# Chunk loads three blocks ahead, keys and batch 0's fetch moved into the expert blocks, and the experts and the feed-forward part in one program

## What was changed

The chunk buffer has four slots instead of two, and the chunk for block g + 3 is loaded in block g. The context is cut and the keys of batch b are made in blocks 29 to 38 and at their end. The rows of `y_scratch` from block 29 on are filled early, in the graph-attention part. The routing also yields the highest block that holds a row of batch 0; GpSimd waits for that block's store alone, fetches the eight tiles of batch 0, and multiplies and adds the first row of each pair itself. The two program blocks are one, so that no engine waits for the others between them; what they share (keys, chunk buffers, small tiles) is allocated outside both.

```diff
+                blank = outer["route"]["y_dram"][FILLED * P:REAL * P, :]
+                sp.dma_start(blank, dram["x"].rearrange("b p t d -> (b p t) d")[0:(REAL - FILLED) * P, :]
+                             ).then_inc(outer["blank"], 16)
...
+        dve.tensor_scalar(rt["last_block"][:, :], self.last[0:1, :], float(FILLED - 1), None, ALU.max)
...
-                def load_chunk(g, j, i):
-                    c = (j + 1) % 2
-                    sp.wait_ge(pre_lo, g)
-                    sp.dma_start(pre_raw[:, c, :], chunk(dram["ffn"], i + (j + 1) // 4, (j + 1) % 4)
-                                 ).then_inc(pre_ld[c], 16)
+            def load_chunk(g, j, i):
+                c = (j + 3) % 4
+                sp.wait_ge(pre_lo, g)
+                sp.dma_start(pre_raw[:, c, :], chunk(dram["ffn"], i + (j + 3) // 4, c)).then_inc(pre_ld[c], 16)
...
+            for c in range(3):
+                sp.dma_start(pre_raw[:, c, :], chunk(dram["ffn"], 0, c)).then_inc(pre_ld[c], 16)
...
+        CUT, MAKE, TURN = {29: 0, 30: 1, 31: 2, 32: 3}, {30: 0, 34: 1, 36: 2, 38: 3}, {31: 0, 35: 1, 37: 2}
...
+                product(GATE, k, w, 0).then_inc(gate_done, 1)
+                turn_hidden(g - 1, 1 - k)
+                for b in at_key(g, MAKE):
+                    key_product(b)
+                for b in at_key(g, TURN):
+                    key_turn(b)
+                product(UP, k, w, 1).then_inc(up_done, 1)
+                if not is_last(g):
+                    for b in at_key(g, MAKE):
+                        pe.wait_ge(kvT_made, b + 1)
+                    for b in at_key(g, TURN):
+                        pe.wait_ge(kv_lo_done, b + 1)
+                    turn_rows((j + 2) % 4, i + (j + 2) // 4 + 1)
+                down(g - 1, 1 - k, last)
...
+            last = pool.value_load(rt["last_block"][0:1, 0:1], min_val=FILLED - 1, max_val=REAL - 1)
+            for k, count in ((0, 16 * (last >> 1) + 32), (1, 16 * ((last + 1) >> 1) + 16)):
+                pool.wait_ge(stored[k], count)
+                pool.tensor_tensor(rt["hold"][:, k:k + 1], ident[:, 0:1], ident[:, 0:1], ALU.mult)
+            for k in range(2):
+                for t in range(TB):
+                    j = 2 * t + k
+                    pool.indirect_dma_start(out=early["pair"][j], out_offset=None, in_=rt["y_dram"],
+                                            in_offset=bass.IndirectOffsetOnAxis(ap=rt["slot"][:, j:j + 1], axis=0)
+                                            ).then_inc(early["fetched"][j], 16)
+            for t in range(TB):
+                row = early["pair"][2 * t]
+                pool.wait_ge(early["fetched"][2 * t], 16)
+                pool.tensor_tensor(row, row, rt["weight"][:, t, 0:1].broadcast_to([P, N]), ALU.mult
+                                   ).then_inc(early["scaled"], 1)
+                pool.wait_ge(early["scaled"], t + 1)
+                pool.tensor_tensor(X[:, t, :], X[:, t, :], row, ALU.add).then_inc(early["added"], 1)
...
-        key_product(0)
-        key_turn(0)
-        key_product(1)
-        key_turn(1)
-        key_product(2)
-        key_turn(2)
         turn(0, 0)
-        key_product(3)
+        turn(0, 1)
+        pe.wait_ge(e["y_done"], REAL + 2)
+        turn(0, 2)
+        turn(0, 3)
         context(0)
         similar(0)
-        key_turn(3)
-        turn(0, 1)
         context(1)
         similar(1)
...
+            with nc.Block() as block:
+                @block.sync
+                def _(sp):
+                    moe_sync(sp)
+                    ffn_sync(sp)
...
```

More of the change, by code:

```diff
@@ L336, in __init__ @@
         self.number = sb("number", [P, 1])
+        self.last = sb("last", [P, 1])
         self.at2b = sb("at2b", [P, 2, J], BF16)
@@ L1470, in moe @@
         down_done = sem("m_down_done")
[L1471 to L1472 removed]
+        early = outer["early"]
+        y_done = early["y_done"] = sem("m_y_done")
+        stored = early["stored"] = [sem(f"m_stored{k}") for k in range(2)]
         gu_lo, dn_lo = sem("m_gu_lo"), sem("m_dn_lo")
[L1474 to L1476 removed]
+        keys, first_key = outer["keys"], outer["first_key"]
+        pre, pre_raw = outer["pre"], outer["pre_raw"]
+        kd_lo, kvT_done, kvT_made, kvT_hi_done, kvT_lo_done, kv_turned, kv_hi_done = (
+            sem("kv_" + n) for n in ("lo", "T_done", "T_made", "T_hi_done", "T_lo_done", "turned", "hi_done"))
+        kv_lo_done = early["kv_lo_done"]
+        pre_ld, pre_kept = ([sem(f"m_pre_{name}{k}") for k in range(n)] for name, n in (("ld", 4), ("kept", 2)))
         pre_hi, pre_lo = sem("m_pre_hi"), sem("m_pre_lo")
@@ L1509, in chunk_pair, with kvT, key, at_key @@
             return store[at].rearrange("o p s n -> (o p) s n")[:, :, CW * (j % 2):CW * (j % 2) + CW]
+        def kvT(b):
+            return kd["c_raw"][:, N * b:N * b + N]
+        def key(b, part):
+            return first_key[:, part, :] if b == 0 else keys[("hi", "lo")[part]][:, b - 1, :]
+        CUT, MAKE, TURN = {29: 0, 30: 1, 31: 2, 32: 3}, {30: 0, 34: 1, 36: 2, 38: 3}, {31: 0, 35: 1, 37: 2}
+        def at_key(g, table):
+            return (table[g],) if isinstance(g, int) and g in table else ()
@@ new lines, in moe_scalar, with act_silu, hidden_hi, rows_hi @@
+        def moe_scalar(act):
+            def act_silu(g, k):
+                act.wait_ge(gate_done, g + 1)
+                act.activation(sg[:, k, :], GATE[k], ACT.Silu).then_inc(silu, 1)
+            def hidden_hi(g, k):
+                act.wait_ge(h_turned, g + 1)
+                act.copy(hT_hi[:, k, :, :], HB.rearrange("p (r n) -> p r n", r=RE)).then_inc(h_hi_done, 1)
+            def rows_hi(g, k):
+                act.wait_ge(x_turned, g + 1)
+                act.copy(xT_hi[:, k, :, :], XB.rearrange("p (d n) -> p d n", d=DC)).then_inc(x_hi_done, 1)
+            def result(g, k, stores):
+                act.wait_ge(down_done, g + 1)
+                act.wait_ge(stored[k], 16 * stores)
+                act.copy(y[:, k, :], ACC[k]).then_inc(y_done, 1)
+            def split(e1, at, ds):
+                act.wait_ge(ld_gu, 16 * DC * e1 + 16 * DC)
+                for d in ds:
+                    act.copy(rt["gu_w_hi"][:, at, d], rt["raw_gu"][:, d].unsqueeze(1)).then_inc(gu_hi, 1)
+            def body(g, j, i):
+                k = (j + 1) % 2
+                entry = table(act, g)
+                act_silu(g, k)
+                hidden_hi(g - 1, 1 - k)
+                for b in at_key(g, MAKE):
+                    kvT_hi(b)
+                for b in at_key(g, TURN):
+                    kv_hi(b)
+                with act.If((entry & NEXT) != 0):
+                    split(number(entry), other(entry), (0, 1))
+                if not is_last(g):
+                    rows_hi(g + 1, 1 - k)
+                with act.If((entry & NEXT) != 0):
+                    split(number(entry), other(entry), (2, 3))
+                result(g - 1, 1 - k, 2 * i + j // 2 + 1)
+                if not isinstance(g, int) or g <= CHUNKS:
+                    chunk_hi(j, i)
+                for b in at_key(g, CUT):
+                    if b == 0:
+                        act.wait_ge(kd["loaded"], 48)
+                        act.copy(kd["wk_hi"][:, :], kd["wk_raw"][:, :]).then_inc(kd["hi"], 1)
+                    s = slice(N * b, N * b + N)
+                    act.copy(kd["c_hi"][:, s], kd["c_raw"][:, s]).then_inc(kd["hi"], 1)
+            def kvT_hi(b):
+                if b >= 1:
+                    for k in range(2):
+                        act.wait_ge(pre_kept[k], 16 * (1 + CHUNKS // 2))
+                act.wait_ge(kvT_made, b + 1)
+                act.copy(key(b, 0)[:, 0:N], kvT(b)).then_inc(kvT_hi_done, 1)
+            def kv_hi(b):
+                act.wait_ge(kv_turned, b + 1)
+                act.copy(key(b, 0)[:, N:2 * N], XB).then_inc(kv_hi_done, 1)
+            def chunk_hi(j, i):
+                act.wait_ge(pre_ld[j], 16 * i + 16)
+                act.wait_ge(pre_kept[j % 2], 32 * i + 16 * (j // 2) + 16)
+                act.copy(pre[:, j % 2, 0, :], pre_raw[:, j, :]).then_inc(pre_hi, 1)
+            act.sem_inc(y_done, 2)
+            split(0, slice(0, 1), range(DC))
+            rows_hi(0, 0)
+            act.wait_ge(ld_dn, 16 * RE)
+            act.copy(rt["dn_w_hi"][:, 0], rt["raw_dn"]).then_inc(dn_hi, 1)
+            act_silu(0, 0)
+            rows_hi(1, 1)
+            split(1, slice(1, 2), range(DC))
+            pipeline(act, body)
+            hidden_hi(REAL - 1, 0)
+            kv_hi(B - 1)
+            result(REAL - 1, 0, (REAL - 1) // 2 + 1)
@@ L1981, with __init__ @@
     HN = N // 2
-    def __init__(self, sb, outer, dram, hid):
+    def __init__(self, sb, outer, hid, o_parts):
         self.X, self.ident, self.negh, self.rt = (outer[k] for k in ("X", "ident", "negh", "route"))
-        self.keys, self.u, self.later, self.dram, sem, ps = (outer["keys"], outer["units"], outer["later"], dram,
-                                                             outer["sem"], outer["ps"])
```

(253 more changed lines are left out.)

894 lines of the change are left out of this document (317 added, 577 removed).

## What the kernel has to compute

```python
def reference(x, ctx_512, ...):                       # x: [4, 512, 512]
    x = x + _L0_xattn_ref(ctx_512, _layernorm(x), ...)         # two graph-attention layers
    x = x + _L0_ffn_ref(_layernorm(x), ...)                    # 8 experts, 2 per token
    x = x + _L1_xattn_ref(_layernorm(x), ctx_512, W_k, ...)    # attention on projected keys
    x = x + _L1_ffn_ref(_layernorm(x), w_gate, w_up, w_down)   # gated, 2 of 4 kept
    return x

# experts: eo = down(silu(x g) * (x u)), g, u: 512 x 352, down: 352 x 512; out = sum over the 2 chosen of tw * eo
# attention: kv = ctx @ W_k.T + b_k; out = p @ kv; sim = out @ kv.T; layernorm over j; softmax (added to x)
# feed-forward: silu(x w_gate) * (x w_up), 2048 wide, keep the 2 largest of each 4, then @ w_down
```

## The kernel as it stood

| what | value |
|---|---|
| device time, median of 3 (lowest, highest) | 1101.19 us (1099.19, 1102.49) |
| profiled execution, its own time | 1097.86 us |
| span of its trace | 1096.2 us |
| TensorE busy | 969.3 us (88%) |
| VectorE busy | 644.6 us (59%) |
| ScalarE busy | 389.6 us (36%) |
| GpSimd busy | 319.1 us (29%) |
| mean DMA rate | 175 GB/s |
| mean granted clock of TensorE | 0.938 |

### Profiler output for the unedited kernel

How to read it: one execution, slowest core, us unless ns; L and a number is a source line. 1 busy time by engine, 2 the same in 40 slices (tenths; PEclk the granted TensorE clock), 3 DMA queues, 4 the chain that set the end, 5 groups by cost and what they waited for, 6 DMA issues and landing times.

```text
span 1096.2 us, 15574 instructions
## 1 busy us (share of the span) xinstructions
PE 969.3 (88%) x4627; PEld 809.3 (74%) x4628; DVE 644.6 (59%) x1439; ACT 389.6 (36%) x682; POOL 319.1 (29%) x399
## 2 busy tenths in 40 slices
PE   4996539889987979944799999999999999999997
PEld 3883338778877879823678888888888888888886
DVE  7996734232223332268479586785876858664446
ACT  4876235343433443323134242242332333221221
POOL 0465025444444444043303132031320411101120
PEclk8998759999988989957799999999999999999999
DMA  8268148877777776152447445275344572445751
GB/s 330 70 145 211 39 147 293 279 274 239 240 269 249 244 244 217 39 183 90 142 153 230 154 116 176 93 240 182 96 144 145 193 229 77 122 148 158 226 139 54
DMA packets 72788, 192.33 MB, mean 175 GB/s; under 512 B 8144, under 2 KB 8272, under 8 KB 71568
## 3 DMA queue, kind: packets, MB, share of 16 engines
q0 software_dynamic: 36784, 104.62, 31.6%
q1 hardware_dynamic: 35936, 86.88, 22.6%
HBM read 143.49 MB, written 47.98 MB: 175 GB/s over the span
## 4 chain that ended last, share of the span: by engine, by line
PE 49%; DVE 5%; ACT 1%; DMA 1%; issue 0%; POOL 0%; DVEq 0%; POOLq 0%
PE ps L78 16%; PE ps L79 16%; PE ps L80 16%; PE ps L1862 1%; DVE raw L2541 1%; DMA moe_rows<-y_scratch,slot 1%; DVE f_hid L2557 1%; DVE f_stats L2217 0%; PE ps L2091 0%; DVE f_x_lo L2231 0%; DVE x L2576 0%; DVE x L2259 0%; DVE x L2207 0%; DVE kv_c_lo L2569 0%; ACT f_x_hi L2157 0%
## 5 line engine op out<-in xcount | busy, mean ns | idle before, releaser
L78 PE MATMUL ps<-f_x_lo,f_w 128*128 128x512 f32 (+1 forms) x520 | 204.6, 393 | 4.7 <-DVE f_x_lo L2231 2.8
L79 PE MATMUL ps<-f_x_hi,f_w 128*128 128x512 f32 (+1 forms) x520 | 203.5, 391 | 0.0
L80 PE MATMUL ps<-f_x_hi,f_w 128*128 128x512 f32 (+1 forms) x520 | 203.4, 391 | 0.0
L1428 ACT ACTIVATE moe_rows<-ps 128x512 f32<-128x512 f32 x64 | 38.2, 598 | 227.9 <-PE ps L80 227.9
L78 PEld LDWEIGHTS ps<-f_x_lo,f_w 128*128 128x128 f32 x520 | 99.2, 191 | 26.5 <-DVE f_x_lo L2231 4.3
L1434 DVE TENSOR_TENSOR f_hid<-moe_rows,ps 128x512 f32<-128x512 f32 x64 | 43.9, 686 | 126.2 <-PE ps L80 118.6
L1729 DVE TENSOR_TENSOR m_hT_lo<-ps,m_hT_hi 128x384 fp32r<-128x384 f32 x39 | 21.7, 557 | 162.6 <-ACT m_hT_hi L1663 162.6
L78 PE MATMUL ps<-gu_w_lo,m_xT_hi 128*128 (+1 forms) x312 | 107.9, 346 | 7.9 <-issue 4.0
L80 PEld LDWEIGHTS ps<-f_x_hi,f_w 128*128 128x128 f32 x520 | 99.3, 191 | 20.3
L79 PEld LDWEIGHTS ps<-f_x_hi,f_w 128*128 128x128 f32 x520 | 99.4, 191 | 19.8
L78 PE MATMUL ps<-f_w,kv_c_hi 128*128 128x512 f32 x256 | 102.3, 400 | 2.3 <-DVE x L2576 2.3
(11 more groups left out here) (340 smaller groups left out, 1945.5 us busy)
## 6 DMA issues: line engine op xcount, KB each, us to landing
f_w<-w_scratch POOLq DMA_DIRECT2D x52, 1024.0 KB, 5.7
f_w<-w_scratch POOLq DMA_DIRECT2D x52, 512.0 KB, 5.2
w_scratch<-m_pre SPq DMA_DIRECT2D x32, 768.0 KB, 4.8
m_pre_raw<-in_ffn SPq DMA_DIRECT2D x32, 384.0 KB, 3.5
raw<-in_moe_gu SPq DMA_DIRECT2D x32, 352.0 KB, 4.2
y_scratch<-m_y SPq DMA_DIRECT2D x39, 256.0 KB, 2.2
raw<-in_moe_dn SPq DMA_DIRECT2D x24, 256.0 KB, 4.2
x<-in_x SPq DMA_DIRECT2D x4, 1024.0 KB, 12.3
```

Of the source, the lines that this page charges most:

```text
L78: eng.matmul(out, lhs_hi, rhs_lo, start=start, stop=False)
L79: eng.matmul(out, lhs_lo, rhs_hi, start=False, stop=False)
L80: return eng.matmul(out, lhs_hi, rhs_hi, start=False, stop=stop)
L1428: act.activation(sg[:, k % 2, :], self.gate_bank(n, r), ACT.Silu).then_inc(self.silu, 1)
```

## Timing with the edit

New time over old: 0.9647, so faster.

| what | before | after |
|---|---|---|
| device time, median of 4 (lowest, highest) | 1100.93 us (1099.19, 1102.49) | 1062.15 us (1060.45, 1063.45) |
| ratio, 95% interval | | 0.9647 [0.9625, 0.9670] |
| span of the trace | 1096.2 us | 1061.5 us |
| copy of block 28's result (blocks counted from 0) | 402.1 us | 374.5 us |
| copy of the last block's result | 466.2 us | 454.8 us |

The kernel is 3.5% faster. The span is 34.7 us shorter, all of it before the first feed-forward product: at block 28 the changed kernel was 27.6 us ahead (402.1 - 374.5), at the last block only 11.4 us (466.2 - 454.8), and between the last block and the first product it won 23.3 more (61.7 against 38.4).

The account below looks back on a forecast made before the run. The prediction saw TensorE losing time in two stretches, the expert blocks (waits behind weight loads) and the transition to the feed-forward part. It summed 1101 - 28 - 22 + 6 = 1057 us, with 1043 to 1074 holding 8 times in 10.

Parts of the forecast that it names:

- The chunk loads, 28 us: Expert blocks: chunks issued three blocks ahead ride over the weight-load bursts, winning 28 us of the 42 lost.
- part of the loss would stay: Expert blocks: waits for chunk stores or gathers keep a part of the 42 us lost; 28 us are won.
- The rate needed to win all of it: Expert blocks: 64.79 MB must pass in some 215 us, over 300 GB/s where 259 were the mean.
- The transition, 22 us: Expert to feed-forward part: fetch, half the adds, key work and program-block gap leave; about 61 us becomes 39, 22 less.
- the 5.97 us of the chain: Transition: batch 0's fetch was first on the chain of waits, 5.97 us from 473.30, and leaves it.
- The 6 us for the keys between the blocks' products: Expert blocks: four keys between expert products cost 5 us of products and transposes and 1 us of waits.
- The early fill of the result scratch: Graph-attention part: the early fill of 2.6 MB delays only the first arguments, which have slack.
- The feed-forward units unchanged: Feed-forward part: its units were said to be unchanged by the change.

## Afterwards

### Why the prediction was right in the large, and wrong on what the moved work costs

The prediction forecast 1057 us by three terms: 28 us less in the expert blocks, 22 us less in the transition to the feed-forward part, 6 us more for the keys between the blocks' products. Measured were 1062.15 us against 1100.93, so the forecast was 5 us too low. The main cause of the gain is shown: chunks loaded three blocks ahead took away ScalarE's seven waits behind the expert weights in the sync engine's queue, 35.0 us in all, and with the loads put back to one block ahead alone the kernel took 1091.15 us, 0.9937 of before instead of 0.9647.

- **The chunk loads, 28 us: right.** The changed kernel led by 27.6 us at block 28, and the loads put back moved the last result copy by 29.1 us. These are differences of single traces, and kernels with the same loads reached block 28 between 373.0 and 377.4 us, so the agreement to a microsecond is partly luck. It was also right that part of the loss would stay: ScalarE waits 11.9 us in five waits for chunk stores, which still stand behind the weights. The rate needed to win all of it, over 300 GB/s, wasn't reached as a mean; it was 282 from 175 to 400 us. The Trainium skill says in DMA: Bandwidth & Descriptors, "Issuing engines are not separate DMA queues", that transfers started by ScalarE, the sync engine or GpSimd all run on the same 16 DMA engines and interleave. The trace agrees: the DMA engines were at full share (1.01) from 365 to 370 us, at 390 GB/s, while the sync engine's and GpSimd's transfers ran side by side.

- **The transition, 22 us: right, 23.3 measured.** Its parts can't be summed: the fetch put behind the last store lengthens the transition by 21.8 us, the keys made behind the blocks one after the other by 18.4 and a border between two program blocks by 3.6, 43.8 in all. Two reasons are likely: in the kernel before, these waits overlapped, and the single changes don't restore its arrangement. No run undid two of them together. The prediction counted of the fetch only the 5.97 us of the chain; in the new form it also carries GpSimd's scaling and adding, about 10.5 us, which hide behind the blocks as well.

- **The 6 us for the keys between the blocks' products: the step that failed, 16.1 measured.** The forecast priced their products at 5 us and their waits at 1 us, and gave the early fetch no cost at all. From block 28's result copy to the last one 64.2 us went by before and 80.3 after. With the fetch put behind the last store it was 73.2 us. So keys and context cuts cost 9.0 us and the fetch 7.1.

The products themselves cost about what was forecast: a later block with a key's products took 7.40 us and one with its transposes 7.11, against 6.69, which makes 4.4 us for four keys (an estimate from these blocks). What was priced too low is the waiting. The dearest block is 29, 11.0 us instead of 6.8, and holds the first key's products. The changed kernel's timeline, 365 to 387 us:

```profile
374.96 0.84 ACT L1777 CAST pre<-pre_raw 128x768 fp32r<-128x768 f32 x1
...
375.70 0.30 ACT L1759 CAST kv_wk_hi<-kv_wk_raw 128x128 fp32r<-128x128 f32 x1
...
375.88 1.81 POOL L1596 TENSOR_TENSOR pre<-pre_raw,pre 128x768 fp32r<-128x768 f32 x1
...
376.03 1.82 DVE L1833 TENSOR_TENSOR kv_wk_lo<-kv_wk_raw,kv_wk_hi 128x128 fp32r<-128x128 f32 x1 [3.32 <-ACT kv_wk_hi L1759]
...
377.78 0.68 DVE L1837 TENSOR_TENSOR kv_c_lo<-kv_c_raw,kv_c_hi 128x512 fp32r<-128x512 f32 x1
...
378.51 0.50 PE L79 MATMUL ps<-kv_c_lo,kv_wk_hi 128*128 128x512 f32 x1 [1.80 <-DVE kv_c_lo L1837]
```

ScalarE's cut of the key weights follows the chunk's. VectorE's remainder of them, a tile of 128x128, took 1.82 us beside GpSimd's remainder of the chunk, and the context's remainder stood behind it. TensorE waited 1.8 us for the context's remainder, and after this its clock fell. The same kernel by windows (busy us and instructions of each engine, then granted clock, DMA share and GB/s):

```profile
378.00:381.00 3.00, 2.49 (x8) 2.25 (x9) 1.67 (x3) 0.42 (x1) 1.50 (x2) 0.67 0.99 270
```

A mean clock of 0.67 is a part of the stretch at 1.2 GHz instead of 2.4. Other runs part the two costs. With the fetches spaced out TensorE waited the same 1.8 us at this place, but its granted clock stayed at 1.00, and the block took 9.5 us. With the same cuts but the key's products behind the blocks it took 7.0 us. That ScalarE had waited 3.2 us for a chunk store in the block before is not the cause: with the loads one block ahead it had not, and the block took 11.0 us all the same.

The 7.1 us of the fetch are one stop. GpSimd issued eight indexed fetches without a break from 418.1 to 427.9 us (its timeline, 417 to 430 us):

```profile
418.11 0.98 POOL L1623 DMA_INDIRECT raw<-y_scratch,slot  x1
...
426.94 0.95 POOL L1623 DMA_INDIRECT raw<-y_scratch,slot  x1 [0.30 <-issue]
427.92 1.05 POOL L1629 TENSOR_TENSOR raw<-raw,weight 128x512 f32<-128x512 f32 x1
```

ScalarE did nothing from 422.7 to 428.0 us, though the gate products that it was to take had ended by 424.1. It went on 0.1 us after the last fetch. With the fetches two at a time, or with plain transfers of the same size, there is no such stop; without the keys it is shorter (9.9 us between the result copies instead of 14.1). That the stop in this block needs the run of indexed fetches is shown. That such a run is enough anywhere is not. In the kernel before, the same eight were issued without a break from 473.3 to 484.0 us, the fifth at 478.8, and ScalarE started four instructions beside the first five, each as soon as VectorE or TensorE let it (its timeline, 466 to 490 us):

```profile
475.08 0.62 ACT L2139 CAST f_w<-f_kvT 128x512 fp32r<-128x512 f32 x1 [8.25 <-DVE f_kvT L2193]
476.25 0.59 ACT L2143 CAST f_w<-ps 128x512 fp32r<-128x512 f32 x1 [0.55 <-PE ps L2081]
478.32 0.62 ACT L2139 CAST f_k_hi<-f_kvT 128x512 fp32r<-128x512 f32 x1 [1.48 <-DVE f_kvT L2193]
479.50 0.59 ACT L2143 CAST f_k_hi<-ps 128x512 fp32r<-128x512 f32 x1 [0.55 <-PE ps L2081]
```

In the expert block it already stood still at that point of the run: the gate products were ready beside the fifth fetch. In the kernel before nothing was due on ScalarE beside the last three. What else it takes, and by which way the fetches reach ScalarE, stays open.

One lead, which no run tested: ScalarE had taken the branches over the two weight cuts some microseconds before. The Trainium skill says in Runtime: NRT & Kernel Launch, "Instruction fetch mechanics", that a taken branch whose target lies outside the current pages "forces a DMA fetch of the target page before execution can continue". The trace speaks against it: the instruction queues moved nothing from 418 to 432 us, the same branches cost nothing when the fetches were spaced, and there is no branch before the second pause, of 1.0 us between the gate's activation and the next cut.

- **The early fill of the result scratch: right.** The argument store that it precedes was issued at 25.48 us (25.63 before), and the first result copy came at 171.2 us (171.1 before).

- **The feed-forward units unchanged: right.** From their first product to the end it took 568.3 us, 568.2 before.

So the traces give 27.6 + 23.3 - 16.1 = 34.8 us, where the forecast was 28 + 22 - 6 = 44. The medians differ by 38.8, as the profiled execution before, at 1097.86 us, was shorter than that kernel's median and the profiled one after, at 1063.27, longer than its own. By the traces the forecast gain was 9 us too large, by the medians 5.

### What to carry to other kernels

A small load that is always needed at once must not be queued behind a large, rare one: issue it far enough ahead to outlast the burst, and look next at the stores, which wait in the same queue. Work moved into a full pipeline can cost more than its busy time; price it by what it stands in front of in each engine's queue, and put it where no block-to-block chain passes (here the keys put back behind the blocks shortened the blocks by 11.6 us and lengthened the transition by 18.4, so the move still paid). Pieces taken off one transition can overlap: undone one by one, they gave 43.8 us where all of them together had gained 23.3.

### What the runs showed of the hardware

Eight indexed fetches of 128 rows in one run on GpSimd (0.95 us each, 1.26 us apart), issued beside an expert block, went with a stop of ScalarE of 5.3 us and a further pause of 1.0 us behind it. The kernel with two program blocks shows the same 5.3 and 1.0, the one with the loads one block ahead 3.9 and 1.7, and the one with the keys behind the blocks 2.9, 2.4 and 1.1. Four runs of two fetches, and eight plain transfers of the same bytes (0.54 us each), went with none. In the kernel before, the eight in one run behind the blocks went with none up to the fifth, and nothing was due on ScalarE beside the others. Subtractions on VectorE of two tiles in SBUF, the core's on-chip memory, took 0.68 us for 128x512 by themselves. Where GpSimd was subtracting a chunk (1.81 to 1.84 us) when they started, the same size took 1.92 us, and the 128x128 one of block 29 took 1.82; each ended 0.1 to 0.6 us after GpSimd's. No run moved one of the two out of the other's way.
